# Sort-by-pair expert kernel: result scatters wait for visit counts computed on the chip, and empty visits get a spare tile

## The diff under test

The table gets a fourth row and 16 more columns: the columns of a 0/1 matrix (`tiles_upto`), multiplied by `visited`, which, summed by the same matmul as the offsets, give the number of real visits to tiles 0 to s. GpSimd loads these counts to registers, eight at a time, and `give_back(s)` waits for its count instead of `BOUND[s]`. `xsT` and `acc` get a 17th tile; the empty visits, still 59 less the real ones and still run in full, read and write that one. It costs a fill of the spare part of `xsT`, a slightly longer fill of `acc`, and one more small operation on VectorE.

```diff
--- before.py
+++ after.py
@@ -65,10 +65,11 @@
         (tile_of * P)[:, None].astype(np.float32),
         ((tile_of + 1) * P)[:, None].astype(np.float32),
         every(np.arange(visits)),
+        (tile_of[:, None] <= np.arange(T)[None, :]).astype(np.float32),
     ]
-    nowhere = [0, (T - 1) * P, (T - 1) * row + D + 1 + E]
+    nowhere = [0, T * P, (T - 1) * row + D + 1 + E]
     table = np.stack([expert_of * wrow, tile_of * P, tile_of * row + D + 1 + expert_of], axis=1) - np.array(nowhere)
-    parts.append(table.astype(np.float32))
+    parts.append(np.concatenate([table, np.ones((D, 1))], axis=1).astype(np.float32))
     last = np.zeros((D, 1), dtype=np.float32)
     last[0:3, 0] = nowhere
     parts.append(last)
@@ -179,16 +180,16 @@
         meets = sb("meets", [P, NP])
         visited = sb("visited", [P, 1])
         order = sb("order", [P, 1])
-        is_visit = sb("is_visit", [P, NI])
-        table = sb("table", [3, NI], I32)
+        picks = sb("picks", [P, NI + T])
+        table = sb("table", [4, NI + T], I32)
 
         xs = sb("xs", [P, T * ROW])
-        xsT = sb("xsT", [P, T * P])
+        xsT = sb("xsT", [P, (T + 1) * P])
         token = sb("token", [P, T], U32)
         h = sb("h", [P, NH, KC, P])
-        acc = sb("acc", [P, T * D])
-
-        at = np.cumsum([0, P, NV, NP, E, T, NP, 1, 1, NI, 3, 1]).tolist()
+        acc = sb("acc", [P, (T + 1) * D])
+
+        at = np.cumsum([0, P, NV, NP, E, T, NP, 1, 1, NI, T, 4, 1]).tolist()
         before = cst[:, at[0]:at[1]]
         kv_mask = cst[:, at[1]:at[2]]
         pair_keys = cst[:, at[2]:at[3]]
@@ -198,9 +199,10 @@
         tile_from = cst[:, at[6]:at[7]]
         tile_to = cst[:, at[7]:at[8]]
         visit_no = cst[:, at[8]:at[9]]
-        table_cols = cst[:, at[9]:at[10]]
-        nowhere = cst[0:3, at[10]:at[11]]
-        assert at[11] == consts.shape[1]
+        tiles_upto = cst[:, at[9]:at[10]]
+        table_cols = cst[:, at[10]:at[11]]
+        nowhere = cst[0:4, at[11]:at[12]]
+        assert at[12] == consts.shape[1]
 
         banks = ctx.enter_context(nc.psum_tensor("banks", [P, 8, 512], F32))
         xT_ps = [banks[:, i % 2, :] for i in range(len(PARTS))]
@@ -209,7 +211,7 @@
         k_ps = [banks[:, i, :].rearrange("p (t d) -> p t d", t=4) for i in (4, 1, 0, 5)]
         rank_ps = banks[:, 5, 0:(T + 1) * NP].rearrange("p (t c) -> p t c", c=NP)
         order_ps = banks[:, 6, 0:1]
-        table_ps = banks[0:3, 6, P:P + NI]
+        table_ps = banks[0:4, 6, P:P + NI + T]
         kv_ps = [banks[:, i, :] for i in (6, 7, 6, 6)]
         num_ps = [banks[:, 2:4, :] if k % 2 == 0 else banks[:, 0:2, :] for k in range(NBLK)]
         gatesT_ps = banks[0:4 * E, 5, :]
@@ -235,6 +237,7 @@
         rows_set = sem("rows_set")
         vext_set = sem("vext_set")
         acc_set = sem("acc_set")
+        spare_set = sem("spare_set")
         start_set = sem("start_set")
         before_set = sem("before_set")
         pe_warm = sem("pe_warm")
@@ -278,6 +281,7 @@
         gatesT_done = sem("gatesT_done")
         gatesT_copied = sem("gatesT_copied")
         table_step = sem("table_step")
+        counts_picked = sem("counts_picked")
         order_done = sem("order_done")
         table_made = sem("table_made")
         table_done = sem("table_done")
@@ -344,7 +348,12 @@
                 table[row:row + 1, i:min(i + LOADS, NI)], engines=[engine], min_val=0, max_val=top,
                 skip_runtime_bounds_check_because="sums of one-hot picks from a table of offsets")[1]
 
-        W_TOP, T_TOP, G_TOP = (E - 1) * WROW, (T - 1) * P, (T - 1) * ROW + D + 1 + E
+        def visits_upto(s, n):
+
+            return nc.values_load_multi_w_load_instructions(
+                table[3:4, NI + s:NI + s + n], engines=[mybir.EngineType.Pool], min_val=1, max_val=NI)[1]
+
+        W_TOP, T_TOP, G_TOP = (E - 1) * WROW, T * P, (T - 1) * ROW + D + 1 + E
 
         @block.sync
         def _(sp):
@@ -462,17 +471,17 @@
                 nc.gpsimd.tensor_copy(token[:, a:b], xs[:].rearrange("p (s c) -> p s c", c=ROW)[:, a:b, D]
                                       ).then_inc(token_done, 1)
 
-            def give_back(s):
-
-                if s == 0:
-                    pool.wait_ge(token_done, len(XGROUPS))
-                    pool.wait_ge(base_out, 16 * NBLK)
-                pool.wait_ge(acc_done, BOUND[s])
+            def give_back(s, visits):
+
+                pool.wait_ge(token_done, len(XGROUPS))
+                pool.wait_ge(base_out, 16 * NBLK)
+                pool.wait_ge(acc_done, visits)
                 nc.gpsimd.indirect_dma_start(
                     out=out_rows, out_offset=bass.IndirectOffsetOnAxis(ap=token[:, s:s + 1], axis=0),
                     in_=acc[:, s * D:(s + 1) * D], in_offset=None, compute_op=ALU.add).then_inc(out_written, 16)
 
             nc.gpsimd.memset(vext[:, :, D:NV], 1.0).then_inc(vext_set, 1)
+            nc.gpsimd.memset(xsT[:, T * P:(T + 1) * P], 0.0).then_inc(spare_set, 1)
             normalise(2)
             normalise(3)
             normalise(4)
@@ -484,8 +493,11 @@
             nc.gpsimd.memset(acc[:], 0.0).then_inc(acc_set, 1)
             for n in range(len(XGROUPS)):
                 token_numbers(n)
+            pool.wait_ge(table_done, 1)
             for s in range(T):
-                give_back(s)
+                if s % LOADS == 0:
+                    counts = visits_upto(s, LOADS)
+                give_back(s, counts[s % LOADS])
 
         @block.scalar
         def _(act):
@@ -705,12 +717,15 @@
                                                op0=ALU.is_lt, op1=ALU.mult).then_inc(table_step, 1)
                 dve.wait_ge(table_step, 3)
                 nc.vector.tensor_reduce(visited[:], meets[:], AX_X, ALU.max).then_inc(table_step, 1)
+                dve.wait_ge(table_step, 4)
+                nc.vector.tensor_scalar(picks[:, NI:NI + T], tiles_upto, visited[:], None, ALU.mult
+                                        ).then_inc(counts_picked, 1)
 
             def order_visits():
                 dve.wait_ge(order_done, 1)
                 nc.vector.tensor_copy(order[:], order_ps).then_inc(table_step, 1)
                 dve.wait_ge(table_step, 5)
-                nc.vector.tensor_scalar(is_visit[:], visit_no, order[:], visited[:], ALU.is_equal, ALU.mult
+                nc.vector.tensor_scalar(picks[:, 0:NI], visit_no, order[:], visited[:], ALU.is_equal, ALU.mult
                                         ).then_inc(table_step, 1)
 
             def keep_table():
@@ -965,7 +980,8 @@
 
             def make_table():
                 pe.wait_ge(table_step, 6)
-                nc.tensor.matmul(table_ps, table_cols, is_visit[:], start=True, stop=True).then_inc(table_made, 1)
+                pe.wait_ge(counts_picked, 1)
+                nc.tensor.matmul(table_ps, table_cols, picks[:], start=True, stop=True).then_inc(table_made, 1)
 
             def keys_values(k):
                 pe.wait_ge(kf_done, k + 1)
@@ -1052,6 +1068,8 @@
                 pe.wait_ge(xsT_act, n // 2 + 1)
                 if n:
                     pe.wait_ge(xsT_dve, (n + 1) // 2)
+                if i == 0:
+                    pe.wait_ge(spare_set, 1)
                 if i < 2:
                     pe.wait_ge(att_done, 2 * NBLK)
                 elif i == 2:
```

## The computation

```python
xn = layernorm(x)
# linear attention, 16 heads of 8, phi = elu + 1
Qf, Kf, V = phi(xn @ Wq), phi(xn @ Wk), xn @ Wv
att = (Qf @ (Kf.T @ V)) / (Qf @ sum(Kf) + 1e-6)          # per head and sequence
# mixture of 8 experts, 128 -> 256 -> 128, the best 2 of each token
probs = softmax(xn @ gate_w.T + gate_b)
vals, idx = top_k(probs, 2)
ffn = sum over the 2 experts e in idx of vals[e] * (relu(xn @ w1[e] + b1[e]) @ w2[e] + b2[e])
return x + att @ Wo + ffn
```

## The kernel as it stood

| what | value |
|---|---|
| median of 3 runs | 113.93 us (113.03 to 114.43) |
| time of the profiled execution | only its span is on record |
| span of the profiled execution | 113.1 us |
| TensorE matmul busy | 98.2 us (87%) |
| ScalarE busy | 61.7 us (55%) |
| VectorE busy | 55.8 us (49%) |
| GpSimd busy | 50.5 us (45%) |
| chain that ended last: first products of the visits (L1062) | 19% |
| chain that ended last: second products (L1075) | 18% |
| chain that ended last: GpSimd scatter (L471) and its queue (L115) | 1% and 2% |
| the 16 result scatters (L471) | 25.0 us busy on GpSimd, 1562 ns each; 33.5 us idle before them, of which 32.3 until the addition on L803 |
| DMA | 15.06 MB, mean 133 GB/s |

### Its profile

How to read it: one execution, slowest core, us unless ns; L and a number is a source line. 1 busy time by engine, 2 the same in 40 slices (tenths; PEclk the granted TensorE clock), 3 DMA queues, 4 the chain that set the end, 5 groups by cost and what they waited for, 6 DMA issues and landing times.

```text
span 113.1 us, 2881 instructions
## 1 busy us (share of the span) xinstructions
PE 98.2 (87%) x770; PEld 89.8 (79%) x770; DVE 55.8 (49%) x222; ACT 61.7 (55%) x175; POOL 50.5 (45%) x61
## 2 busy tenths in 40 slices
PE   6948796999998999789969999999799999999600
PEld 6937675697777889579958999999799999999500
DVE  0898589799979932303423333334333333433400
ACT  4369796733662121156735676776467767666200
POOL 5026402577777684110005005051423558787870
PEclk9999999999999999999999999999999999999996
DMA  3996000012111147888873646658747787994522
GB/s 95 298 319 245 9 6 0 0 66 62 50 53 50 54 123 231 214 231 269 261 217 103 127 136 163 169 148 172 148 121 163 159 174 165 198 168 66 46 23 23
DMA packets 16704, 15.06 MB, mean 133 GB/s; under 512 B 1937, under 2 KB 16273, under 8 KB 16561
## 3 DMA queue, kind: packets, MB, share of 16 engines
q1 hardware_dynamic: 13584, 12.50, 37.9%
q0 software_dynamic: 2816, 2.18, 13.7%
q10 hardware_dynamic: 288, 0.20, 0.6%
HBM read 11.64 MB, written 3.23 MB: 131 GB/s over the span
## 4 chain that ended last, share of the span: by engine, by line
PE 61%; DMA 11%; DVE 8%; ACT 6%; issue 4%; SPq 3%; POOLq 2%; POOL 1%; DVEq 0%
PE banks L1062 19%; PE banks L1075 18%; DMA w_now<-in_w1b 9%; PE banks L980 4%; PE banks L1031 4%; PE banks L1026 4%; PE banks L1001 3%; ACT xrow L508 2%; DMA x_tok<-in_x 2%; PE banks L913 2%; PE banks L1012 2%; POOLq L115 2%; PE banks L925 2%; PE banks L958 2%; POOL out L471 1%
## 5 line engine op out<-in xcount | busy, mean ns | idle before, releaser
L556 ACT ACTIVATE h<-banks,w_now 128x128 f32<-128x128 f32 x118 | 36.8, 364 | 20.4 <-PE banks L1062 20.1
L471 POOL DMA_INDIRECT out<-acc,token x16 | 25.0, 1562 | 33.5 <-DVE acc L803 32.3
L803 DVE SCALAR_TENSOR_TENSOR acc<-banks,xs,acc 128x128 f32 x59 | 20.7, 351 | 37.9 <-PE banks L1075 37.4
L1062 PE MATMUL banks<-xsT,w_now 128*128 x236 | 36.5, 278 | 1.9 <-DMA w_now<-in_w1b 1.7
L1075 PE MATMUL banks<-w_all,h 128*128 x236 | 36.0, 277 | 0.2 <-DVE acc L803 0.2
L1062 PEld LDWEIGHTS banks<-xsT,w_now 128*128 128x128 f32 x236 | 31.0, 192 | 2.8 <-issue 2.7
L1075 PEld LDWEIGHTS banks<-w_all,h 128*128 128x128 f32 x236 | 30.9, 192 | 0.6 <-issue 0.5
L455 POOL DMA_INDIRECT sorted_dram<-xrow,slot x16 | 16.2, 1011 | 5.4 <-issue 4.3
L540 ACT COPY attT<-banks 128x512 f32<-128x512 f32 x4 | 2.3, 585 | 7.2 <-PE banks L1012 7.2
L913 PE MATMUL banks<-wkvg_f,xT 128*128 128x136 f32 x32 | 4.8, 289 | 1.6 <-ACT xT L514 1.5
L980 PEld LDWEIGHTS banks<-vext,kf 128*128 128x128 f32 x32 | 4.1, 190 | 2.7 <-DVE kf L755 2.7
(11 more groups left out here) (99 smaller groups left out, 107.8 us busy)
## 6 DMA issues: line engine op xcount, KB each, us to landing
w_now<-in_w1b SPq DMA_DIRECT2D x59, 129.0 KB, 2.8
w_all<-in_w SPq DMA_DIRECT2D x1, 1032.0 KB, 7.0
out<-res SPq DMA_DIRECT2D x4, 256.0 KB, 3.3
xs<-sorted_dram SPq DMA_DIRECT2D x3, 276.0 KB, 4.5
x_tok<-in_x SPq DMA_DIRECT2D x3, 256.0 KB, 4.4
xs<-sorted_dram SPq DMA_DIRECT2D x2, 138.0 KB, 2.4
x_tok<-in_x SPq DMA_DIRECT2D x2, 128.0 KB, 2.4
sorted_dram<-xrow,slot POOLq DMA_INDIRECT x16, 2.4
```

Source lines behind the costliest of these rows:

```text
L471: nc.gpsimd.indirect_dma_start(out=out_rows, out_offset=bass.IndirectOffsetOnAxis(ap=token[:, s:s + 1], axis=0), in_=acc[:, s * D:(s + 1) ...
L556: nc.scalar.activation(h[:, i % NH, c, :], h_ps[i % NHP][:, c * P:(c + 1) * P], ACT.Relu, bias=w1_now[:, i % NW, H + c:H + c + 1]).then_in ...
L803: nc.vector.scalar_tensor_tensor(out=mine, in0=y_ps[i % NYP], scalar=xs[:, bass.ds(goff, 1)], in1=mine, op0=ALU.mult, op1=ALU.add).then_in ...
L1062: last = nc.tensor.matmul(h_ps[i % NHP][:, c * P:(c + 1) * P], w1_now[:, i % NW, c * P:(c + 1) * P], xsT[:, bass.ds(toff, P)], start=True, ...
```

## Timing with the edit

The edit saved 1.0% of the run time.

| | before | after |
|---|---|---|
| median of 20 runs each | 114.54 us (113.03 to 115.8) | 114.0 us (112.14 to 118.02) |
| time of the profiled execution | only its span is on record | 112.14 us |
| span of the profiled execution | 113.1 us | 110.3 us |
| 59th addition ends | 107.25 us | 105.27 us |
| last scatter starts | 108.24 us | 105.48 us |

The ratio is 0.9897, with a 95% interval of 0.9856 to 0.9937: 1.2 us less of 114.54 us (0.7 to 1.6). It leaves disturbed runs out, which the medians of the table do not.

The account below looks back on a forecast made before the run. The second half was taken as bound by TensorE's 59 visits, leaving only the tail to gain. Sum: 113.93 - 1.5 (one or two empty visits) + 0.2 (costs), about 112.6 us, range 111.0 to 114.1.

Parts of the forecast that it names:

- The visits are untouched, the gain is in the tail: Kernel's second half: all 59 visits stay back to back on TensorE; only the tail behind them can get shorter.
- Early scatters alone give 0.7 us: Tail: with GpSimd free and no empty visit, the last scatter starts at 107.55 for 108.24, so 0.7 us.
- One or two empty visits, 0.57 us for the first: Tail: last additions lie 0.57 apart, so one empty visit gives 1.25 us, two 1.8; one or two expected.
- That scatter starts about 0.3 us behind the addition: Tail: with GpSimd free, the last scatter starts about 0.3 us behind the addition of the last real visit.
- The costs: Small VectorE operation and 16 more table columns, together 0.1 us; scatters falling in the stretch 56 to 62, perhaps 0.2 us.
- The way to the other side: First scatters, released in a bunch, delay weights; register loads hold GpSimd; no empty visit: 115.5 us; chance of slower 0.05.
- Spreading the scatters eased DMA from 90 to 100 us: Stretch 90 to 100: gets lighter from GpSimd 7.43 busy, DMA 0.89, but TensorE, busy 9.99 of 10 us, gains nothing.
- The chain's final step: Span's end: 1.86 us to the end of the last scatter's issue and queue work, then the write's landing until 113.1.

## Review

### Why the prediction was right, with terms mis-sized

The forecast was 112.6 us from 113.93, 1.3 us or 1.2% less, and within 2%. Measured were 1.2 us less (0.7 to 1.6; ratio 0.9897, 0.9856 to 0.9937). **The main cause is that the worst-case waits released the late tiles' result scatters too late and too close together for GpSimd.** A scatter takes 1.86 us from start to start, and from tile 7, released at visit 43, each tile was released two visits (1.79 us) behind the one ahead. So nine scatters stood in a row from 93.22 us on, with one pause of 0.14 us beyond the usual 0.30, and the last started at 108.24 us, 0.99 us behind the end of the last addition. With real counts GpSimd is free at the end. A run with the real counts but with the last scatter still waiting for all 59 visits, and only one wait ahead of each scatter, kept that gain alone: its time behind the last addition was 5.2 us for 5.85, and the kernel 0.8 us (0.2 to 1.5) faster than before.

- **The visits are untouched, the gain is in the tail: right as far as shown.** All 59 visits run, with 59 additions in both. The time from the end of the last addition to the end of the span (the tail) went from 5.85 to 5.03 us, 0.8 us, which the measured interval holds. The two profiles differ by 2.8 us, but the changed kernel alone, profiled twice, ended its 59th addition at 105.27 and at 106.92 us, and 1.34 us of that was there at the fourth addition, before any result scatter started. In each of the six variants of the changed kernel, itself included, the difference of its tail to the 5.85 us before lies within the interval of its measured time. The one with the real counts as constants had a tail 0.8 us shorter and was 0.8 us (0.1 to 1.4) faster.
- **Early scatters alone give 0.7 us: right**, 0.67 us by that run's tail. The prediction read the late start from the scatter directly ahead, which had waited for the 57th addition, and the trace bears this out: addition's end 106.10, 0.28 us to that scatter, 1.86 us to the last. It overlooked that the row of scatters behind tile 7 held the last one nearly as long, to 108.10 us by an estimate of eight times 1.86 from 93.22. A kernel with real counts for tiles 8 to 15, so with no late wait for tile 14, and worst-case waits for 0 to 7 still had the whole row, a 6.3 us tail, and a ratio of 1.0051 to the kernel before (1.0 to 1.0102). About 0.5 us of that tail are the later start at the head of its row, told below.
- **One or two empty visits, 0.57 us for the first: right, at the low end.** The data has 58 real visits of 59. The last scatter waiting for 58 rather than 59, all else equal, cut the tail from 5.2 to 4.7 us. The sum took 1.5 us of gain, between one and two; the figure for the one that there is was 1.25.
- **"That scatter starts about 0.3 us behind the addition": this term was mis-sized.** It started 0.79 us behind. The diff moved the waits for `token_done` (the tiles' token numbers are there) and `base_out` (attention's part of `out` is stored) out of `if s == 0`, so every scatter had three waits, and the wait for the addition became an instruction of its own (16 in the trace, 1 before), with 0.49 us of issue behind it. With the same counts as constants the lag was 0.79 us too; with the two idle waits back under `if s == 0` it was 0.28 us, the tail 4.7 us, and the kernel 1.7 us (0.8 to 2.5) faster than before. So the change gave back 0.5 us of some 1.3 us that it could win at the tail. The sign was in the profile before: there tile 0 alone had three waits, and its scatter started at 60.42, 0.85 us behind the end of the eighth addition at 59.57, against 0.28 us for later ones. The Trainium skill, in Perfetto Trace Analysis, Identifying Dependency Chains, says that an instruction that waits on several engines may get EventSemaphore instructions ahead of it for the further conditions; by that, this trace agrees, with 16 for 1.
- **The costs: not shown.** The two named add up to 0.3 us, of which the sum carried 0.2. The 0.1 us for the longer table was not isolated: the fourth addition ended at 54.62 us before and between 53.96 and 55.40 in the seven profiles with that table. The 0.2 us in the stretch from 56 to 62 us did not come: TensorE was busy 5.84 and 5.20 us of 6 there in the two profiles of the changed kernel, after 4.72 before. With the waits set back to the worst case and the rest of the change kept it was 5.28, so that stretch varies by itself.
- **The way to the other side did not occur.** It had the early scatters delay the visits' weights and the register loads hold GpSimd, with no empty visit. In the first profile after, three scatters went out back to back from 59.14 us on with no such delay. The register loads held GpSimd once: the scatter of tile 8 started 1.51 us behind its addition, against 0.79 with constants, far from the end and at no cost there.
- **Spreading the scatters eased DMA from 90 to 100 us (0.89 to 0.70) and gained nothing there: right**, as TensorE was busy 9.99 us of 10 before and 10.00 after. No gain of the visits with spread scatters is shown: from the fourth addition to the 59th it took 51.3 to 52.9 us in the five profiles with early scatters, and 51.6 to 52.6 in the three with a row of late scatters. A few tenths either way stay open.
- **The chain's final step** was read as 1.86 us behind the start of the last scatter. It starts at 107.93, 0.31 us ahead of that. The sum uses the 4.9 us from the scatter's start to the end, so nothing hangs on it.

That the total came out so near is in part luck. For one empty visit the prediction's own gain is 1.25 us; less the 0.5 us of the separate wait that leaves 0.75, and the traces account for 0.8 of the measured 1.2 us. The other 0.4 us no trace explains; they lie within the interval. The time itself was 114.0 us, near the upper end of the stated 111.0 to 114.1, for a kernel before that came out at 114.54 us and not at the 113.93 of the sum.

### What to carry to other kernels

Where late work is released in steps, compare the steps with the server's time for one: releases 1.79 us apart on an engine that needs 1.86 us make a queue that lasts nearly to the end, and the fix has to begin at its head: right counts for its second half alone gained nothing here. Ahead of an instruction on the final path, keep only the wait that comes last, and leave conditions met once to the first of the row: here two idle waits cost 0.5 us of the 1.3 us to be won. Compare tails, not spans, where two profiles of one program differ by more than the change is worth.

### What the runs showed of the hardware

- A wait for one semaphore that was part of the indirect DMA on GpSimd let it start 0.28 us behind the end of the releasing addition. The same wait as an instruction of its own (0.04 us) took 0.79 us, of which 0.49 was issue. The lag was the same whether the wait was against a constant or a register. Where the wait was already met, scatters stood 1.86 us apart in either form.
- Loading eight counts from the table to registers kept GpSimd's sequencer from 78.04 to 81.75 us, 3.7 us, of which 1.89 were one load from the table and the rest eight steps of 0.22 us.
- An indirect scatter of 128 rows of 512 bytes took 1.55 us on GpSimd, and from its start to the end of the span 4.8 to 5.0 us passed in all eight profiles. The Trainium skill, in Perfetto Trace Analysis, DMA Instruction — SWDGE (GPSIMD), says that the profiler ends such an instruction once the descriptors are written, not once the data has moved. The trace agrees: in the kernel with one wait for each scatter, scatters landed 3.3 to 5.2 us behind their start, where GpSimd's rows lasted 1.55 to 1.61. In the changed kernel GpSimd's last row ended at 107.03 us and the span at 110.3, so 3.3 us of the tail are behind it.
- One program's visits ended at 105.27 us in one execution and at 106.92 us in another.
